# Two LayerNorm and PSUM layouts of a windowed-attention layer: normalised x1 in place of folded statistics, separate banks for the attention products, and another order of the step

**Profile.** How to read it: one execution, slowest core, us unless ns; L and a number is a source line. 1 busy time by engine, 2 the same in 40 slices (tenths; PEclk the granted TensorE clock), 3 DMA queues, 4 the chain that set the end, 5 groups by cost and what they waited for, 6 DMA issues and landing times.

```text
span 1635.9 us, 17854 instructions; the slowest of 8 cores (1626.5 to 1635.9 us)
## 1 busy us (share of the span) xinstructions
PE 931.5 (57%) x4712; PEld 374.4 (23%) x4712; DVE 526.2 (32%) x1764; ACT 388.8 (24%) x675; POOL 324.9 (20%) x324
## 2 busy tenths in 40 slices
PE   0185346655765566565555576655755666655653
PEld 0031002222322232222221232222322232222221
DVE  0002433343044313434443013433144313344342
ACT  3332114222222222222200333222222232222200
POOL 0000005222122212222210114222122203222200
PEclk9987555676776676766667775665866686666666
DMA  5500000001000010000000200001000010000000
GB/s 145 171 29 1 0 1 1 13 14 56 10 14 27 14 52 13 14 13 14 27 14 13 90 26 1 13 13 63 3 19 21 14 52 14 14 26 14 13 13 26
DMA packets 15874, 44.57 MB, mean 27 GB/s; under 512 B 3091, under 2 KB 5539, under 8 KB 15782
## 3 DMA queue, kind: packets, MB, share of 16 engines
q0 software_dynamic: 9216, 33.56, 5.6%
q1 hardware_dynamic: 6566, 9.87, 2.2%
HBM read 26.65 MB, written 16.78 MB: 27 GB/s over the span
## 4 chain that ended last, share of the span: by engine, by line
PE 49%; DVE 24%; issue 12%; ACT 6%; DMA 5%; DVEq 1%; POOL 1%; SPq 0%; ACTq 0%; POOLq 0%
PE pW L815 13%; PE pW L663 10%; PE pW L440 8%; DVE attn L616 5%; DVE scr L676 5%; PE pW L589 3%; DMA xs<-x 3%; PE pS L534 2%; PE pT L638 2%; PE pW L819 2%; PE pW L667 1%; DVE pre L838 1%; DVE attnT L646 1%; DVE x1T L792 1%; PE pW L822 1%
## 5 line engine op out<-in xcount | busy, mean ns | idle before, releaser
L552 ACT ACTIVATE EX<-pS,expbias 128x512 bf16<-128x512 f32 x384 | 236.6, 683 | 484.0 <-PE pS L534 484.0
L566 POOL TENSOR_TENSOR EX<-EX,maskl_s 128x512 bf16<-128x512 bf16 x128 | 144.4, 1150 | 519.4 <-ACT EX L552 519.4
L566 POOL TENSOR_TENSOR EX<-EX,maskr_s 128x512 bf16<-128x512 bf16 x128 | 144.5, 1147 | 303.8 <-ACT EX L552 303.6
L589 PE MATMUL pW<-VB,EX 128*128 128x65 bf16 x1536 | 88.9, 222 | 182.7 <-DVE attn L616 151.1
L815 PE MATMUL pW<-wrt,x1T 128*128 128x512 bf16 x256 | 110.8, 582 | 136.2 <-DVE x1T L792 136.2
L663 PE MATMUL pW<-wo_sb,attnT 128*128 128x512 bf16 x512 | 175.6, 505 | 2.4 <-DVE attnT L646 2.4
L440 PE MATMUL pW<-XT,wq_sb 128*128 128x512 bf16 x512 | 128.0, 417 | 8.9 <-DVE XT L420 8.9
L838 DVE SCALAR_TENSOR_TENSOR pre<-pW,pre1b 128x512 f32<-128x512 f32 x64 | 44.3, 692 | 262.4 <-PE pW L822 262.4
L589 PEld LDWEIGHTS pW<-VB,EX 128*128 128x128 bf16 x1536 | 73.7, 115 | 208.1 <-issue 207.6
L616 DVE TENSOR_SCALAR attn<-pW,Rrec 128x64 bf16<-128x64 f32 x512 | 110.2, 278 | 15.1 <-DVE Rrec L607 1.4
L410 PE MATMUL pT<-identb,x_tm 128*128 128x128 bf16 x256 | 32.2, 306 | 145.0 <-ACT x_tm L400 128.7
(11 more groups left out here) (104 smaller groups left out, 933.3 us busy)
## 6 DMA issues: line engine op xcount, KB each, us to landing
xs<-x POOLq DMA_DIRECT2D x32, 512.0 KB, 4.5
y<-outst POOLq DMA_DIRECT2D x32, 512.0 KB, 3.0
wstage<-wq SPq DMA_DIRECT2D x4, 512.0 KB, 3.9
xs<-wq SPq DMA_DIRECT2D x4, 512.0 KB, 4.3
wstage<-wo SPq DMA_DIRECT2D x4, 512.0 KB, 4.1
xs<-wo SPq DMA_DIRECT2D x4, 512.0 KB, 4.2
wstage<-wk SPq DMA_DIRECT2D x1, 512.0 KB, 4.3
xs<-wv SPq DMA_DIRECT2D x1, 512.0 KB, 4.5
```

The costliest lines, as they stand in the source:

```text
L552: i = sca.activation(EX[:, exi * 512:(exi + 1) * 512], pS[quad][:, :], AF.Exp, bias=expbias[:])
L566: i = gps.tensor_mul(EX[:, exi * 512:(exi + 1) * 512], EX[:, exi * 512:(exi + 1) * 512], m[:]) \
L589: i = ten.matmul(pbank[:, hh * 65:(hh + 1) * 65], EX[:, exi * 512 + hh * 128: exi * 512 + (hh + 1) * 128], VB[:, (kb + 1) * 130 + g * 65: ...
```

**Old kernel.**

| what | value |
|---|---|
| time, median of 2 runs | 1642.96 us (1642.46 to 1643.47) |
| profiled execution: time, span of its slowest core | 1637.44 us, 1635.9 us |
| PE (TensorE) busy | 931.5 us (57%) |
| DVE (VectorE) busy | 526.2 us (32%) |
| ACT (ScalarE) busy | 388.8 us (24%) |
| POOL (GpSimd) busy | 324.9 us (20%) |
| mean granted TensorE clock, share of full | 0.692 |
| chain that ended last | PE 49%, DVE 24%, issue 12%, ACT 6%, DMA 5% |

**Task.**

```python
q = (x @ Wq + bq); k = (x @ Wk + bk); v = (x @ Wv + bv)   # 16 heads of 64, 2 key/value heads
...
k_win = kp[:, :, idx]          # 256 keys around each query, zeros beyond the ends
v_win = vp[:, :, idx]
scores = jnp.einsum('bgrsd,bgswd->bgrsw', qg, k_win)
probs = jax.nn.softmax(scores, axis=-1)
out = jnp.einsum('bgrsw,bgswd->bgrsd', probs, v_win)
...
attn = out @ Wo + bo
x = _layernorm(x + attn)       # LayerNorm 1, gives x1
# ffn: W_real, W_imag (512 x 512) are unfolded from two small factors each
out_real = x_real @ W_real.T - x_imag @ W_imag.T + bias_real
out_imag = x_real @ W_imag.T + x_imag @ W_real.T + bias_imag
x = _layernorm(x + concat(out_real, out_imag))   # LayerNorm 2
```

**Patch.** LayerNorm 1 is applied: `pre1` (f32) is normalised by `x1norm_unit` to `x1_tm` (bf16), which the transposes, the feed-forward and the residual of LayerNorm 2 read. The statistics' transposes, `srow`, `wbar_row` and its products, and the rescaling in LayerNorm 2 are gone. Scores use two banks instead of four; the attention products use the other two, and no longer pW. The feed-forward and LayerNorm 2 work on tile k-2 instead of k-3 (18 steps instead of 19), and the units have another order.

```diff
-            ev_wb = None
-            for half in range(2):
...
-                    i = ten.matmul(pW[0][0:1, :], ones_col[:],
-                                   wsrc[:, wc * 512:(wc + 1) * 512],
-                                   start=(c == 0), stop=(c == 7)) if cur == "t" else None
...
     # sc_unit
-                    E.wait(E.res(f"scb{quad}")["f"])
+                    E.wait(E.res(f"scb{quad % 2}")["f"])
-                i = ten.matmul(pS[quad][:, :], lhsT, rhs, start=True, stop=True,
+                i = ten.matmul(pS[quad % 2][:, :], lhsT, rhs, start=True, stop=True,
     # exp_unit
-                E.res(f"scb{quad}")["f"] = ev_e
+                if gq == 1:
+                    E.res(f"scb0")["f"] = E.ev[f"exp_{S % 2}_{c}_{pair * 2}"]
+                    E.res(f"scb1")["f"] = ev_e
     # av_unit, recip_unit, normts_unit
-            pbank = pW[quad % 2]
+            bank = 2 + quad % 2
-                E.wait(E.res(f"pW{quad % 2}")["f"])
+                E.wait(E.res(f"avb{quad % 2}")["f"])
-                        pbank[:, hh * 65:(hh + 1) * 65],
+                        pS[bank][:, hh * 65:(hh + 1) * 65],
     # ln1_unit: pre1b (bf16, 3 tiles) becomes pre1 (f32, 2 tiles); new behind rstd1_unit:
+        def x1norm_unit(b, S):
+            ring = S % 2
+            slot = S % 8
+            c0 = ring * 8
+            rx1 = E.res(f"x1{ring}")
             if cur == "v":
                 E.wait(E.ev[f"rstd1_{ring}"])
+                E.wait(rx1["f"])
                 E.bar("v")
...
+            i = vec.tensor_scalar(x1_tm[:, ring * 1024:(ring + 1) * 1024],
+                                  pre1[:, ring * 1024:(ring + 1) * 1024],
+                                  st1[:, c0 + 3: c0 + 4],
+                                  rstd1[:, ring:ring + 1], ALU.add, ALU.mult) \
+                if cur == "v" else None
...
     # ffn_unit
-                E.wait(E.ev[f"srow_{ring}"])
-            ten.matmul(pW[half][:, :], srow[0:1, ring * 256: ring * 256 + 128],
-                       wbar_row[0:1, half * 512:(half + 1) * 512],
-                       start=False, stop=False) if cur == "t" else None
-            i = ten.matmul(pW[half][:, :], srow[0:1, ring * 256 + 128: ring * 256 + 256],
+            i = ten.matmul(pW[half][:, :], ones_row[:],
                            beta_row[0:1, half * 512:(half + 1) * 512],
```

The order of the units in a step (S = tile k, P = k-1, Q2 = k-2, Q3 = k-3; sc c,p = scores and exponentials of key block c, pair p):

```diff
-sc 0,0 | x1t Q3, ffn Q3 half 0 | sc 0,1 | ffn Q3 half 1 | masks 0 | ln2out Q3 | sc 1,0 | av P 0, av P 1 |
-sc 1,1 | recip, normts P 0 and 1 | av P 2, av P 3 | sc 2,0, mask | recip, normts P 2 and 3 | attnT P |
-statT Q2 | wo P half 0 | sc 2,1, mask | wo P half 1 | ln1 P | rstd1 P
+sc 0,0 | av P 0 | sc 0,1, masks 0 | av P 1 | x1t Q2, ffn Q2 half 0 | recip, normts P 0 and 1 | sc 1,0 |
+av P 2 | ffn Q2 half 1 | sc 1,1 | av P 3 | recip, normts P 2 and 3 | attnT P | sc 2,0, mask | ln2out Q2 |
+wo P half 0 | sc 2,1, mask | wo P half 1 | ln1 P | rstd1 P | x1norm P
```

More of the change, by code:

```diff
@@ L67, in build_nc @@
     attnT = sb("attnT", [128, 2 * 1024], BF16)
-    pre1b = sb("pre1b", [128, 3 * 1024], BF16)
+    x1_tm = sb("x1_tm", [128, 2 * 1024], BF16)
     x1T = sb("x1T", [128, 2 * 1024], BF16)
+    pre1 = sb("pre1", [128, 2 * 1024], F32)
     pre2 = sb("pre2", [128, 2 * 1024], F32)
[L71 to L75, removed]
     outst = sb("outst", [128, 2 * 1024], F32)
@@ L173, in schedule @@
             vec.memset(ones_row[:], 1.0)
-            vec.memset(ones_col[:], 1.0)
             i = vec.memset(VB[:], 0.0)
@@ L552, in exp_unit @@
                     i = sca.activation(EX[:, exi * 512:(exi + 1) * 512],
-                                       pS[quad][:, :], AF.Exp, bias=expbias[:])
+                                       pS[quad % 2][:, :], AF.Exp, bias=expbias[:])
                 ev_e = E.inc("s", i if cur == "s" else None)
                 E.ev[f"exp_{S % 2}_{c}_{quad}"] = ev_e
-                E.res(f"scb{quad}")["f"] = ev_e
+                if gq == 1:
+                    E.res(f"scb0")["f"] = E.ev[f"exp_{S % 2}_{c}_{pair * 2}"]
+                    E.res(f"scb1")["f"] = ev_e
         def mask_unit(b, S, c, pair):
@@ L607, in recip_unit @@
                 i = vec.reciprocal(Rrec[:, ring * 16 + quad * 4: ring * 16 + (quad + 1) * 4],
-                                   ap3(pW[quad % 2], 64, [[512, 128], [65, 4]]))
+                                   ap3(pS[2 + quad % 2], 64, [[512, 128], [65, 4]]))
             E.inc("v", i)
@@ L618, in normts_unit @@
                          ring * 1024 + quadcol[quad] + (hh + 1) * 64],
-                    ap3(pW[quad % 2], hh * 65, [[512, 128], [1, 64]]),
+                    ap3(pS[bank], hh * 65, [[512, 128], [1, 64]]),
                     Rrec[:, ring * 16 + quad * 4 + hh: ring * 16 + quad * 4 + hh + 1],
@@ L622, in normts_unit @@
             ev_nq = E.inc("v", i)
-            E.res(f"pW{quad % 2}")["f"] = ev_nq
+            E.res(f"avb{quad % 2}")["f"] = ev_nq
             if quad == 3:
@@ L672, in wo_unit, with lnstats @@
                 rt["f"] = E.ev[f"wo_{ring}_{half}"]
-        def lnstats(stt, c0, pre_getter, eps):
+        def lnstats(stt, c0, pre_getter):
             steps = [
@@ L682, in lnstats @@
                 lambda: vec.tensor_scalar(stt[:, c0 + 5:c0 + 6], stt[:, c0 + 2:c0 + 3],
-                                          1.0 / 1024.0, eps, ALU.mult, ALU.add),
+                                          1.0 / 1024.0, EPS, ALU.mult, ALU.add),
                 lambda: vec.tensor_tensor(stt[:, c0 + 4:c0 + 5], stt[:, c0 + 3:c0 + 4],
@@ L699, in ln1_unit @@
             ring = S % 2
-            p3 = S % 3
             slot = S % 8
             c0 = ring * 8
-            rx1 = E.res(f"x1{p3}")
-            ev_add = None
             for half in range(2):
@@ L708, in ln1_unit @@
                     E.wait(E.res(f"xtm{slot}")["r"])
-                    if half == 0:
-                        E.wait(rx1["f"])
                 i = vec.scalar_tensor_tensor(
-                    pre1b[:, p3 * 1024 + half * 512: p3 * 1024 + (half + 1) * 512],
+                    pre1[:, ring * 1024 + half * 512: ring * 1024 + (half + 1) * 512],
                     pW[half][:, :], 1.0,
@@ L718, in ln1_unit @@
                 E.res(f"pW{half}")["f"] = ev_add
-            E.res(f"xtm{slot}")["f"] = ev_add
-            rx1["r"] = ev_add
-            ev_var = lnstats(st1, c0, lambda: pre1b[:, p3 * 1024:(p3 + 1) * 1024], EPS)
+            ev_var = lnstats(st1, c0, lambda: pre1[:, ring * 1024:(ring + 1) * 1024])
             E.ev[f"var1_{ring}"] = ev_var
@@ L737, in rstd1_unit @@
             E.ev[f"rstd1_{ring}"] = E.inc("s", i)
-            i = None
+        def x1norm_unit(b, S):
[3 more added lines that the diff above has]
+            rx1 = E.res(f"x1{ring}")
             if cur == "v":
                 E.wait(E.ev[f"rstd1_{ring}"])
+                E.wait(rx1["f"])
                 E.bar("v")
-                vec.tensor_copy(spair[:, ring * 2: ring * 2 + 1], st1[:, c0 + 3:c0 + 4])
-                i = vec.reciprocal(st1[:, c0 + 4:c0 + 5], rstd1[:, ring:ring + 1])
@@ L754, in statT_unit, with x1t_unit @@
+            ev_x1 = E.inc("v", i)
+            E.res(f"xtm{slot}")["f"] = ev_x1
+            rx1["r"] = ev_x1
+            E.ev[f"x1ev_{ring}"] = ev_x1
+        def x1t_unit(b, S):
             ring = S % 2
             rpt = E.res("pT")
[L756 to L777, removed]
             rxt = E.res(f"x1T{ring}")
-            rx1 = E.res(f"x1{p3}")
+            rx1 = E.res(f"x1{ring}")
@@ L785, in x1t_unit @@
                 i = ten.transpose(pT[:, c * 128:(c + 1) * 128],
-                                  pre1b[:, p3 * 1024 + c * 128: p3 * 1024 + (c + 1) * 128],
+                                  x1_tm[:, ring * 1024 + c * 128: ring * 1024 + (c + 1) * 128],
                                   identb[:]) if cur == "t" else None
@@ L804, in ffn_unit @@
                 E.wait(rb["f"])
-                E.wait(E.ev[f"srow_{ring}"])
                 if b == 0 and S == 0:
-                    E.wait([ev_wrt, ev_wit, ev_betarow, E.ev.get("wbar")])
+                    E.wait([ev_wrt, ev_wit, ev_betarow])
             for c in range(8):
@@ L840, in ln2out_unit @@
                     pW[half][:, :], 1.0,
-                    pre1b[:, p3 * 1024 + half * 512: p3 * 1024 + (half + 1) * 512],
+                    x1_tm[:, ring * 1024 + half * 512: ring * 1024 + (half + 1) * 512],
                     ALU.mult, ALU.add,
@@ L846, in ln2out_unit @@
             rx1["f"] = ev_add
[L847 to L861, removed]
+            ev_var = lnstats(st2, c0, lambda: pre2[:, ring * 1024:(ring + 1) * 1024])
             i = None
@@ L872, in ln2out_unit @@
             ev_rstd = E.inc("s", i)
-            i = None
+            ro = E.res(f"outst{ring}")
             if cur == "v":
                 E.wait(ev_rstd)
[L876 to L881, removed]
                 E.wait(ro["f"])
@@ L886, in ln2out_unit @@
                                   st2[:, c0 + 3: c0 + 4],
```

(62 more changed lines are left out.)

**Effect.** The edit saved 12.6% of the run time.

| | before | after |
|---|---|---|
| time, median | 1641.98 us (8 runs) | 1434.77 us (9 runs) |
| ratio | | 0.8743, 95% interval 0.8729 to 0.8757 |
| span of the profiled execution's slowest core | 1635.9 us | 1435.2 us |
| PE busy | 931.5 us | 857.9 us |
| mean granted TensorE clock of that core | 0.692 | 0.740 |

A forecast was written before the change was run, and what follows sets the result against it. It took in-order TensorE as the bound, idle about 13 us of each 33.9 us step. Saving 5.4 us a step, 172 us in 32 steps, plus drain steps and column sums made 200 us: 1445 us, range 1390 to 1525.

The forecast's parts named there:

- four waits: TensorE's step: score pair behind first exponentials 4.3 us, x1T copy 1.1, last normalisation 2.3, attnT copy 1.1; idle 8.8 us.
- 1.2 us of matmuls: TensorE, each step: two statistics transposes (about 0.6 us) and two row products (about 0.3 us each) are removed.
- the sum of the prediction: Whole kernel: 5.4 us a step, 172 us in 32 steps, plus drain steps and column sums, 200 us in all.
- the shorter loop: End of each batch: one drain step goes, estimated at 2 x 10 us.
- The weights' column sums: Column sums of the weights are no longer computed, estimated to save 8 us.
- the shared banks and VectorE's order: Attention products 2 and 3: own banks and second LayerNorm behind the attnT copy should remove their 5.4 us wait.
- the rest of the sum: Terms besides the LayerNorm form: step idle falling from 13 to 8.8 us, and drain steps of 2 x 10 us.
- the strongest way to a slower time: TensorE's clock kept low by spread waits: 7.0 us given back for 5.4 saved, about 1665 us; slower by over 2% 0.04.

**Why the prediction was right.**

**The main cause, shown from both sides.** The largest part of the 207 us, 123 of them, comes from the order of VectorE's work. TensorE runs in order, and in the kernel before its attention products for quads 2 and 3 stood behind the whole second LayerNorm, which VectorE and ScalarE did ahead of the normalisation of quads 0 and 1. Moving only that LayerNorm's squares, scalars and output behind the copy of attnT, with the old banks, took the kernel from 1642.9 to 1519.9 us, and TensorE's wait for that normalisation from 151.1 to 4.0 us. Putting the second LayerNorm back in front in the changed kernel, there ahead of the normalisation of quads 2 and 3, took it from 1434.8 to 1513.9 us. The 123 us of the first move are not wait alone: with the shorter waits the granted clock rose, and by estimate a quarter to a third of them is the same matmuls run faster.

**The step.** The prediction read one step of 33.9 us with 13 us of idle time. It expected four waits to remain, 8.8 us in all, and 1.2 us of matmuls to go, so 5.4 us less. The four waits, forecast at 4.3, 1.1, 2.3 and 1.1 us, measured 4.27 us (scores behind the first exponentials, in the step shown), 1.12 us (x1T copy), 2.5 us (80.1/32, last normalisation) and 1.2 us (36.1/30, Wo). That is the mechanism as forecast. But the step that was read is one of the quick ones. On the mean of 24 steps (those without Q, K and V products and not at a sequence's start) a step went from 35.4 to 28.8 us, 6.6 less: 4.5 of idle time where 4.2 were forecast, and 2.1 of busy time where 1.2 were. The surplus of 0.9 us a step fits the higher clock, which the sum of the prediction put at nothing.

**The sum.** The two profiled spans lie 200.7 us apart (the medians 207). By parts that is: 178.6 us in 28 steps (four of them with Q, K and V products); 10.6 us lost in the first step of each sequence, since feed-forward work begins a step earlier; 10.5 us won in the passage between the sequences (137.3 to 126.8) and 18.2 us behind the last tile's first Wo half (51.5 to 33.3); and 4.0 us up to the first Wo half (261.2 to 257.2). The second to fourth together, 18 us, fit the shorter loop, estimated at 20. The weights' column sums, estimated at 8 us, had matmuls that were busy 7.5 us and waited 5.5 us in the kernel before, about 13; in the 4.0 us they are mixed with waits for loading, which differ by several us from core to core.

**The banks.** The prediction named the shared banks and VectorE's order in one sentence. They are not equal causes: the new banks alone made the kernel 0.8% slower (1655.4 us), and nothing was gained in a step, because the scores then waited for exponentials behind the same LayerNorm, with 193 us of waits at scores and products against 195. With the folded LayerNorm kept, the new banks, the rest of the new order and the shorter loop together came to 1515.1 us, only 5 us below the one move of the second LayerNorm's statistics. That the banks let the additions that empty the feed-forward's banks come late as well is their likely use in the change; no run tests it.

**What the LayerNorm form is worth.** It was sized by the TensorE instructions it removes, 1.2 us a step and 8 us once, 46 us. With new order and banks but the folded form the kernel took 1515.1 us, so the form is worth 80 us there. About half (37.5 us) is TensorE time; the other half is wait, most of it on a longer way from the first LayerNorm to the next scores, 7.20 against 5.14 us in the steps shown. That way holds a pass of squares of 2.90 us on the mean where the changed kernel's takes 1.85 us, because masks on GpSimd run at that moment. But this collision does not explain the price: with each step's last masks on GpSimd held back until the first LayerNorm has its variance, in both kernels, the difference was 91 us (1511.3 against 1420.5), 68 of them busy time of TensorE, which in the folded kernel then ran at a lower clock. This term of the sum was mis-sized, and that the total came out within 11 us (1445 against 1434.8) is in part luck: the gain of order and banks together, 128 us, was smaller than the rest of the sum, 154 us, and the two errors cancelled.

**The clock.** It was called the strongest way to a slower time: the spread waits might keep it low through a step. It went the other way. In the kernel before, 13 of the 24 steps ran at a mean granted clock below 0.66, in the changed kernel none below 0.72; over the whole span it rose from 0.692 to 0.740, and the feed-forward's matmuls with `wit` took 397 ns each on the mean in place of 558. The loss that was feared does exist: when the folded kernel had its last masks held back, 46 us of wait went and 37 us of busy time came with the same matmuls, at a mean clock of 0.699 to 0.710 against 0.717 to 0.724.

**What to carry to other kernels.**

When an in-order engine waits for a bank, look at what its releaser does just before: moving work that nobody awaits (statistics and output of a finished tile) behind the item that is awaited gave 123 us here, and more banks alone gave nothing. A fold that saves a pass over data is to be sized by the chain it sits on, its scalars, transposes and collisions, and not by its own matmuls alone. A wait taken away can come back as a lower clock, or bring a higher one on top, so read TensorE's busy time beside its waits, and over many steps: here steps of one kernel with the same idle time took 33.7 and 36.6 us.

**What the hardware did that was not expected.**

**VectorE and GpSimd block each other.** The pass of squares (both operands in SBUF) took 1.23 us by itself. In the kernel with new order and banks and the folded LayerNorm, started at 1036.44 while two masks ran on GpSimd from 1035.94 to 1038.20, it ended at 1039.29, 1.09 us behind them: it looks blocked, not slowed. The other way round, two masks beside such a pass took 3.24 us in place of 2.26 (from 1075.17 in the changed kernel). The Trainium skill, SBUF — State Buffer, section "Who interferes with whom", says that a VectorE instruction with two SBUF inputs contends with a GpSimd instruction that reads SBUF, and that the ports the two share are held as an exclusive lock. The traces agree: with the last masks of a step held back the first LayerNorm's pass there fell from 2901 to 1473 ns on the mean, the four steps that have masks and no hold included (3.19 to 3.21 us there, 1.23 in the others). The pass does not always wait so long: beside the masks at 1075.17 it took 1.51 us, so it did not wait for both. What decides between the two no run here settles. The same hold made the changed kernel 14 us faster.

**A shorter wait, a later rise of the clock.** In that folded kernel TensorE waited 5.75 us, began at 1042.01, and a pair of scores was back to 0.39 us at 1050.61, eight feed-forward matmuls later; the granted clock was 0.50 from 1042 to 1050 and 1.00 from 1051. With the last masks held back it waited 4.04 us, began at 1034.22, and still took 1.90 us for four matmuls at 1044.00, the next four, at 1045.69, 1.35 us; here the clock was 0.50 up to 1046 and 1.00 from 1047. The rise from 1.2 to 2.4 GHz came over 11 us after the wait in place of under 9. What sets the moment of the rise no run here settles; TensorE's busy time in the whole trace is 37 us longer with the masks held, with the same instructions.
